# Layer norm statistics of a feed-forward stage: tile sums on VectorE and one float product each, with the row and square buffers held twice

## What was changed

The row sum over the four partition tiles is formed first on VectorE, by a strided reduction from 4 x 256 to 256 elements, once for the mean (after the residual is added) and once for the variance (after the squares). TensorE then needs one plain float32 matmul of 256 columns for each statistic, where it had eight split ones. The splitting of the rows and of the squares falls away: two ScalarE copies and two GpSimd subtractions of 1024 elements for each piece, with the buffers p_hi and p_lo. The buffers h, aux and dev get a place for each of the two pieces, with semaphores of their own, and the loads ahead of the loop and in it are placed anew; the first chunk's two pieces now both stand among the first four of the 16 weight splits.

```diff
-    SUMMED, HIGH, MEAN, CENTRED, SQUARED, VAR, ROOT, SCALED, DONE = 0, 0, 2, 2, 3, 4, 4, 5, 6
+    SUMMED, MEAN, CENTRED, SQUARED, VAR, ROOT, SCALED, DONE = 0, 2, 2, 3, 4, 4, 5, 6
+    ADDED, MEANT, CENTRE, SPREAD = 2, 3, 4, 5
-        h = m.sb("h", [P, KT, PT])
-        aux = m.sb("aux", [P, KT, PT])
+        h = m.sb("h", [P, PIECES, KT, PT])
+        aux = m.sb("aux", [P, PIECES, KT, PT])
-        p_hi, p_lo = (m.sb(f"p_{x}", [P, KT, PT], F32R) for x in ("hi", "lo"))
-        dev = m.sb("dev", [P, PT])
+        dev = m.sb("dev", [P, PIECES, PT])
...
-            def load_after(q, b, hf, p):
+            def load_piece(r, b, hf, p):
                 c = slice(hf * CH + p * PT, hf * CH + (p + 1) * PT)
-                sp.wait_ge(ln_dve, q * DVE_STEPS + 2)
+                sp.wait_ge(ln_dve[1 - p], (r if p else r - 1) * DVE_STEPS + ADDED)
                 load_x(b, c)
-                sp.wait_ge(ln_lo, 2 * q + 2)
-                load_inverse(b, c)
-                sp.wait_ge(y_ready, q + 1)
-                load_att(b, c)
+                sp.wait_ge(ln_dve[p], r * DVE_STEPS)
+                load_inverse(b, c, p)
+                sp.wait_ge(y_ready, PIECES * r + p - 1)
+                load_att(b, c, p)
...
             load_x(0, slice(0, PT))
-            load_att(0, slice(0, PT))
+            load_att(0, slice(0, PT), 0)
+            load_att(0, slice(PT, CH), 1)
             load_weights(range(2))
             sp.wait_ge(packed_ready, 1)
             sp.dma_start(inverse.rearrange(lines, c=P // (B * H)), packed).then_inc(packed_stored, 16)
             sp.wait_ge(packed_stored, 16)
-            load_inverse(0, slice(0, PT))
-            load_weights(range(2, 5))
-            load_after(0, 0, 0, 1)
-            load_weights(range(5, 11))
-            load_after(1, *following(0, 0), 0)
-            load_weights(range(11, 2 * WP))
+            load_inverse(0, slice(0, PT), 0)
+            load_inverse(0, slice(PT, CH), 1)
+            sp.wait_ge(ln_dve[0], ADDED)
+            load_x(0, slice(PT, CH))
+            load_weights(range(2, 10))
+            load_piece(1, *following(0, 0), 0)
+            load_weights(range(10, 2 * WP))
...
         def _(pool):
             def low_parts(hf, p, q):
-                for k, src in ((0, h), (1, aux)):
-                    pool.wait_ge(ln_hi, 2 * q + k + 1)
-                    nc.gpsimd.tensor_tensor(p_lo[:, :, :], src[:, :, :], p_hi[:, :, :].bitcast(FP32), ALU.subtract
-                                            ).then_inc(ln_lo, 1)
...
         def _(act):
-            def high(hf, p, q):
-                act.wait_ge(ln_dve, q * DVE_STEPS + 2)
-                nc.scalar.activation(p_hi[:, :, :], h[:, :, :], ACT.Copy).then_inc(ln_hi, 1)
-
-            def square(hf, p, q):
-                act.wait_ge(ln_dve, q * DVE_STEPS + 3)
-                nc.scalar.activation(aux[:, :, :], h[:, :, :], ACT.Square).then_inc(squared, 1)
-                act.wait_ge(squared, q + 1)
-                nc.scalar.activation(p_hi[:, :, :], aux[:, :, :], ACT.Copy).then_inc(ln_hi, 1)
+            def square(p, r):
+                act.wait_ge(ln_dve[p], r * DVE_STEPS + CENTRE)
+                nc.scalar.activation(aux[:, p, :, :], h[:, p, :, :], ACT.Square).then_inc(squared[p], 1)
...
         def _(dve):
+            def over_tiles(src, to):
+                return nc.vector.tensor_reduce(to, src.rearrange("p k n -> p n k"), AX.X, ALU.add)
+
+            def summed(p, r):
...
+                nc.vector.tensor_tensor(h[:, p, :, :], h[:, p, :, :], xin[:, :, :], ALU.add).then_inc(ln_dve[p], 1)
+                dve.wait_ge(ln_dve[p], s + ADDED)
+                over_tiles(h[:, p, :, :], aux[:, p, 0, :]).then_inc(ln_dve[p], 1)
...
+            def deviation(p, r):
+                dve.wait_ge(squared[p], r + 1)
+                over_tiles(aux[:, p, :, :], dev[:, p, :]).then_inc(ln_dve[p], 1)
...
             split_weights(range(0, 2))
-            summed(0)
+            summed(0, 0)
             split_weights(range(2, 3))
-            centred(0)
+            centred(0, 0)
+            summed(1, 0)
+            deviation(0, 0)
+            centred(1, 0)
+            scaled(0, 0)
+            deviation(1, 0)
             split_weights(range(3, 4))
-            scaled(0)
-            split_weights(range(4, 5))
-            summed(1)
-            split_weights(range(5, 7))
-            centred(1)
-            split_weights(range(7, 9))
-            scaled(1)
-            split_weights(range(9, 2 * WP))
+            scaled(1, 0)
+            split_weights(range(4, 2 * WP))
...
                         for p in at(f, CENTRED):
-                            centred(q + p)
+                            centred(p, n + 1)
+                        for p in at(f, SQUARED):
+                            deviation(p, n + 1)
...
         def _(pe):
-            def statistic(k, q):
-                pe.wait_ge(ln_lo, 2 * q + k + 1)
-                n = 0
-                for part in (p_hi, p_lo):
-                    for t in range(KT):
-                        last = nc.tensor.matmul(stat[:, k, 0:PT], mean_w[:, :], part[:, t, :], start=n == 0,
-                                                stop=n == 2 * KT - 1)
-                        n += 1
-                last.then_inc(ln_stat, 1)
+            def statistic(k, p, r):
+                pe.wait_ge(ln_dve[p], r * DVE_STEPS + (MEANT, SPREAD)[k])
+                nc.tensor.matmul(stat[:, k, 0:PT], mean_f[:, :], (aux[:, p, 0, :], dev[:, p, :])[k], start=True, stop=True
+                                 ).then_inc(ln_stat[p], 1)
...
-            for p in range(PIECES):
-                statistic(0, p)
-                statistic(1, p)
+            for k in range(2):
+                for p in range(PIECES):
+                    statistic(k, p, 0)
```

More of the change, by code:

```diff
@@ L1025, in feed_forward @@
         assert KT * CH == 2 * WF * D
-        mean_w = m.sb("mean_w", [P, P], F32R)
         mean_f = m.sb("mean_f", [P, P])
@@ L1042, in feed_forward @@
         x_loaded = m.sem("x_loaded")
[L1043 to L1050, removed]
+        inverse_loaded = m.sems("inverse_loaded", PIECES)
+        att_loaded = m.sems("att_loaded", PIECES)
+        ln_dve = m.sems("ln_dve", PIECES)
+        ln_stat = m.sems("ln_stat", PIECES)
+        squared = m.sems("squared", PIECES)
+        rooted = m.sems("rooted", PIECES)
         y_hi_ready = m.sem("y_hi_ready")
@@ L1061, in feed_forward @@
         block = m.block()
-        DVE_STEPS = 2 + 1 + 2 + KT
+        DVE_STEPS = SPREAD + 2 + KT
         def raw_piece(k):
@@ L1076, in load_x, with load_inverse, load_att @@
                 sp.dma_start(xin[:, :, :], x[bass.ds(b * D, D), c].rearrange("(k p) n -> p k n", p=P)).then_inc(x_loaded, 16)
[L1078 to L1084, removed]
-            def load_after(q, b, hf, p):
+            def load_inverse(b, c, p):
+                for to, src in by_head(inverse, b, c, aux[:, p, :, :]):
+                    sp.dma_start(to, src).then_inc(inverse_loaded[p], 16)
+            def load_att(b, c, p):
+                sp.dma_start(h[:, p, :, :], att[bass.ds(b * D, D), c].rearrange("(k p) n -> p k n", p=P)
+                             ).then_inc(att_loaded[p], 16)
+            def load_piece(r, b, hf, p):
                 c = slice(hf * CH + p * PT, hf * CH + (p + 1) * PT)
-                sp.wait_ge(ln_dve, q * DVE_STEPS + 2)
+                sp.wait_ge(ln_dve[1 - p], (r if p else r - 1) * DVE_STEPS + ADDED)
                 load_x(b, c)
-                sp.wait_ge(ln_lo, 2 * q + 2)
-                load_inverse(b, c)
-                sp.wait_ge(y_ready, q + 1)
-                load_att(b, c)
+                sp.wait_ge(ln_dve[p], r * DVE_STEPS)
+                load_inverse(b, c, p)
+                sp.wait_ge(y_ready, PIECES * r + p - 1)
+                load_att(b, c, p)
             lines = "r (c n) -> (r c) n"
@@ L1124, in _ @@
                     n = b * NCH + hf
-                    load_after(PIECES * (n + 1), *following(b, hf), 1)
-                    load_after(PIECES * (n + 1) + 1, (b + 1) % B, hf, 0)
+                    load_piece(n + 1, *following(b, hf), 1)
+                    load_piece(n + 2, (b + 1) % B, hf, 0)
                     for t in range(KT):
@@ L1135, in _ @@
             sp.wait_ge(x_loaded, 16 * loads)
-            sp.wait_ge(inverse_loaded, P // DH * 16 * loads)
-            sp.wait_ge(att_loaded, 16 * loads)
+            for p in range(PIECES):
+                sp.wait_ge(inverse_loaded[p], P // DH * 16 * (NCHUNK + 2 - p))
+                sp.wait_ge(att_loaded[p], 16 * (NCHUNK + 2 - p))
         @block.gpsimd
@@ L1141, in low_parts @@
             def low_parts(hf, p, q):
-                for k, src in ((0, h), (1, aux)):
-                    pool.wait_ge(ln_hi, 2 * q + k + 1)
-                    nc.gpsimd.tensor_tensor(p_lo[:, :, :], src[:, :, :], p_hi[:, :, :].bitcast(FP32), ALU.subtract
-                                            ).then_inc(ln_lo, 1)
```

(86 more changed lines are left out.)

## What the kernel has to compute

```python
att_h = att.transpose(0, 2, 1, 3).reshape(Bq, Sq, D_MODEL)
att_h = att_h + q
att_h = _layer_norm(att_h, ln_g, ln_b)
ff = jax.nn.gelu(att_h @ W1.T + b1, approximate=False) @ W2.T + b2
return ff + att_h

def _layer_norm(x, g, b):
    mu = jnp.mean(x, axis=-1, keepdims=True)
    var = jnp.mean((x - mu) ** 2, axis=-1, keepdims=True)
    return (x - mu) * jax.lax.rsqrt(var + LN_EPS) * g + b
```

## Baseline

| | |
|---|---|
| time, median of 3 runs | 3348.37 us (3340.78 to 3348.38) |
| the profiled execution's own time, its span | 3353.22 us, 3351.6 us |
| TensorE busy over the span | 2966.3 us (89%) |
| VectorE busy over the span | 1918.4 us (57%) |
| ScalarE, GpSimd busy over the span | 1326.4 us (40%), 1558.2 us (46%) |
| feed-forward stage, 1205 to 1285 us: TensorE, VectorE busy, granted clock | 15.87 us, 49.09 us, 0.54 |
| feed-forward stage, 1340 to 1500 us: TensorE, VectorE busy, granted clock | 154.78 us, 68.33 us, 1.00 |
| TensorE's waits for g_lo from VectorE, 1330 to 2210 us | 16.2 us in 14 waits, longest 1.3 us |

### One profiled run, no edit

The page is one execution under the profiler, slowest core; times in us unless marked ns, Lnnn a source line. Parts: engine busy times, 40 slices in busy tenths (PEclk is TensorE's granted clock), DMA queues, the critical chain, the costliest instruction groups (busy, mean ns, idle before and its releaser), DMA issues. The chain is left out here.

```text
span 3351.6 us, 43494 instructions
## 1 busy us (share of the span) xinstructions
PE 2966.3 (89%) x15712; PEld 1924.1 (57%) x15712; DVE 1918.4 (57%) x3013; ACT 1326.4 (40%) x2357; POOL 1558.2 (46%) x704
## 2 busy tenths in 40 slices
PE   4999987999999927999999995638999999999947
PEld 3888874545545415878788784534444444444436
DVE  6565645666666435444434343767777777777533
ACT  1222212555555622222222222213666666666611
POOL 3232322566555531222211224446776877866655
PEclk8999995999999968999999997877999999999979
DMA  5565655444444133111111113545242424242059
GB/s 197 192 204 190 207 172 125 115 115 115 113 114 114 39 107 88 45 45 44 51 35 41 51 44 104 179 150 141 55 98 67 99 55 111 55 98 55 17 179 294
DMA packets 237150, 362.17 MB, mean 108 GB/s; under 512 B 19761, under 2 KB 127794, under 8 KB 236978
## 3 DMA queue, kind: packets, MB, share of 16 engines
q1 hardware_dynamic: 207346, 273.76, 29.7%
q0 software_dynamic: 19904, 68.73, 6.7%
q10 hardware_dynamic: 9728, 17.31, 1.5%
HBM read 240.71 MB, written 118.49 MB: 107 GB/s over the span
## 5 line engine op out<-in xcount | busy, mean ns | idle before, releaser
L810 ACT ACTIVATE att_probs<-att_t_bank 128x512 f32<-128x512 f32 (+3 forms) x1792 | 865.9, 555 | 627.8 <-PE att_t_bank L913 622.0
L763 POOL TENSOR_TENSOR att_probs<-att_probs 128x2048 f32<-128x2048 f32 (+1 forms) x224 | 884.7, 3950 | 491.4 <-PE att_acc L931 489.4
L841 DVE TENSOR_REDUCE att_row_max<-att_s_bank 128x1 f32<-128x512 f32 (+3 forms) x1024 | 637.4, 634 | 331.8 <-PE att_s_bank L892 252.7
L892 PE MATMUL att_s_bank<-att_ks,att_qs 96*128 96x512 f32 (+3 forms) x1792 | 727.8, 428 | 64.8 <-DMA att_ks<-scratch_k1l 42.8
L913 PE MATMUL att_t_bank<-att_qs,att_ks 97*128 97x512 f32 (+3 forms) x1792 | 674.3, 397 | 13.3 <-DMA att_qs<-att_neg_max 10.4
L892 PEld LDWEIGHTS att_s_bank<-att_ks,att_qs 96*128 96x128 f32 x1792 | 344.2, 197 | 485.6 <-DVE att_unit_max L841 156.0
L841 DVE TENSOR_REDUCE att_unit_max<-att_s_bank 128x1 f32<-128x512 f32 (+3 forms) x768 | 473.4, 616 | 170.6 <-PE att_s_bank L872 127.8
L931 PE MATMUL att_acc<-att_probs,att_vs 128*32 128x512 f32 (+3 forms) x3584 | 439.1, 562 | 22.5 <-POOL att_probs L750 22.4
L913 PEld LDWEIGHTS att_t_bank<-att_qs,att_ks 97*128 97x128 f32 x1792 | 339.3, 194 | 83.5 <-ACT att_probs L810 36.3
L1286 DVE CAST ffn_g_hi<-ffn_gelu 128x512 fp32r<-128x512 f32 x128 | 85.1, 665 | 355.8 <-ACT ffn_gelu L1199 355.4
L1199 ACT ACTIVATE ffn_gelu<-ffn_hid,ffn_b 128x512 f32<-128x512 f32 x128 | 88.2, 689 | 420.1 <-PE ffn_hid L1319 420.0
(11 more groups left out here) (142 smaller groups left out, 4163.5 us busy)
## 6 DMA issues: line engine op xcount, KB each, us to landing
scratch_v<-proj_full SPq DMA_DIRECT2D x64, 256.0 KB
att_qs<-scratch_q0h SPq DMA_DIRECT2D x64, 256.0 KB, 6.7
att_ks<-scratch_k0h SPq DMA_DIRECT2D x32, 512.0 KB, 9.9
att_vs<-scratch_v SPq DMA_DIRECT2D x32, 512.0 KB, 4.8
scratch_att<-att_att_sb ACTq DMA_DIRECT2D x64, 256.0 KB, 3.5
att_qs<-scratch_q1h SPq DMA_DIRECT2D x64, 256.0 KB, 7.8
att_ks<-scratch_k1h SPq DMA_DIRECT2D x32, 512.0 KB, 10.1
q_raw<-scratch_x POOLq DMA_DIRECT2D x10, 1024.0 KB, 9.8
```

Of the source, the lines that this page charges most:

```text
L763: nc.gpsimd.tensor_tensor(to, to, probs[:, (g + 1) % PROBS, :, 0:w2], ALU.add).then_inc(added, 1)
L810: nc.scalar.activation(probs[:, g % PROBS, h, 0:w], t_bank[:, u % TBANKS, 0:w], ACT.Exp, scale=SCALE).then_inc(exps, 1)
L841: nc.vector.tensor_reduce(to[:, half % 2, h * HT + t:h * HT + t + 1], s_bank[:, i % SBANKS, 0:w], AX.X, ALU.max).then_inc(s_free, 1)
L892: last = nc.tensor.matmul(to[:, 0:w], qs[0:ROWS, n % RING, hf, h, t * P:(t + 1) * P], ks[0:ROWS, n % RING, h, k0:k0 + w], start=True, stop ...
```

## On the chip

The edit saved 0.7% of the run time.

The changed kernel takes 3322.72 us (median of 4 runs, 3320.36 to 3327.3) against 3347.57 us for the kernel before (median of 4 runs, 3340.78 to 3348.38): 24.9 us less, ratio 0.993 with a 95% interval of 0.9913 to 0.9947. The forecast was 3313 us, between 3297 and 3334.

A forecast was written before the change was run, and what follows sets the result against it. The prediction took TensorE to set the pace in the feed-forward loop and VectorE ahead of it. Gains of 15, 10 and 10 us summed to 35 us, giving 3313 us, between 3297 and 3334.

The forecast's parts named there:

- Shorter statistics: Feed-forward loop, TensorE: one float product (about 0.47 us) replaces eight split matmuls (0.95 us), 32 statistics, 15 us gained.
- Ahead of the loop: Before TensorE's first output product: a shorter layer-norm chain closes VectorE's idle gaps, then weight loads set the pace; 10 us gained.
- The wait at slot 1: Each chunk's start: without ScalarE's copy gelu(1) comes earlier, so TensorE's 1.26 us wait for g_lo goes; 8 x 1.26 = 10 us.
- The new reduction: VectorE at a chunk's start: it takes about as long as the add, 1.23 us, so g_lo is ready before TensorE.
- a slow strided reduction: VectorE in the loop: at 8 us instead of 1.23 it holds g_lo, time about 3400 us; slower was given 0.03.

## Looking back

### Why the prediction was right, and which of its terms was wrong

The main cause of the 24.9 us is that TensorE, which sets the pace in the feed-forward loop, has less in its way there: the loop fell from 747.3 to 724.5 us. About 11 us of that are a wait for the low part of gelu(1) that went in seven of the eight chunks, and 12 us are shorter statistics. Ahead of the loop only 1.5 us were gained. The forecast of 3313 us was a sum of three terms, 35 us. Against 15, 10 and 10 us the stage shows 12.0, 10.8 and 1.5 us: two were near, the third was by far too large, and the measured time lay within 3297 to 3334 us because that range was wide enough to hold the miss.

**Shorter statistics, forecast 15 us: the price was right, 12 us arrived.** The forecast took a float product of 256 columns as four split ones, 0.47 us, in place of eight, 0.95 us. In the trace after it costs 0.44 us, and with each float product issued twice two chunks took 3.5 us longer, 0.44 us for each of eight. The saving is thus 0.51 us, 16 us for 32 statistics. At the end of the loop 12.0 us arrive: that is the difference between the changed kernel (724.5 us) and the kernel before with only the wait removed (736.5 us). One pause of TensorE in the changed kernel's loop, with slow matmuls behind it, takes 3.2 us of the rest. Another 1.0 us is lost in the loop's first slot, 8.44 against 7.47 us: the granted clock was still 0.50 from 4 to 6 us after the first output product, where it was 0.98 in the kernel before with only the wait removed. The Trainium skill, "FP8 and Floating Point Precision", section "TensorE Precision Notes", says that true FP32 makes four passes through the array; by that rule, the trace agrees: 0.44 us against 0.12 us for one split matmul of the same columns is 3.7 times as much.

**The wait at slot 1, forecast 10 us: near in size, partly by luck, and half of its cause missed.** TensorE waited about 1.26 us for the low part of gelu(1) in seven of the eight chunks; the forecast counted eight. Each wait cost 1.53 us and not 1.26: matmuls in the flow start 0.23 us apart though each record is 0.39 us long, so the idle time in brackets leaves out some 0.15 us, and the slot behind a wait took 6.54 us instead of 6.42. Seven times 1.53 is 10.7 us: two errors nearly cancelled. The forecast blamed ScalarE's copy of the rows, which stood ahead of gelu(1). With that copy moved behind gelu(1) in the kernel before, the loop fell by 10.8 us; GpSimd's subtraction, which follows the copy, then also started later, after the cast. With the copy left in front, and only GpSimd's first subtraction held back until VectorE had split gelu(1), it fell by 10.3 us as well. So gelu(1) came 1.7 us late, and then VectorE's cast, which takes 0.43 us alone, took 2.15 us, from 1388.87 to 1391.02, because GpSimd ran from 1388.33 to 1390.73. The loss in the second step was as large as in the first, 1.7 us each. Taking away the second alone removed the wait; it left g_lo(1) ready 0.45 us before TensorE took it. That the first alone would do as well is an estimate, by which 0.44 us would be left. The change takes away both at once. The Trainium skill, "SBUF — State Buffer", section "SBUF: two separate sides", says that a VectorE instruction in a two-port mode and a GpSimd instruction take a shared port pair as an exclusive lock for the whole instruction; the trace agrees, as the cast, which began 0.54 us after GpSimd's instruction, ended 0.29 us behind it.

**The new reduction, estimated at 1.23 us: wrong, and nearly costly.** It took 1.98 us. The forecast had left VectorE 1.1 us of slack at slot 1; about 0.1 us was there. With this reduction made twice the wait came back at 1.6 us in each chunk but the first, the loop grew by 16.1 us, 13.1 of them by these waits, and the kernel took 3338.12 us. The forecast's rival, a slow strided reduction that turns the gain into a loss, was therefore the right one to name: by that slack, waits would begin at about 2.1 us for a reduction (an estimate). The second new reduction, that of the squares, and the second piece's mean showed no wait of TensorE in the changed kernel's loop.

**Ahead of the loop, forecast 10 us: this step failed, 1.5 us.** The forecast put VectorE's idle gaps ahead of the loop down to the layer norm's chain through ScalarE, GpSimd and slow matmuls, and held that a shorter chain would let VectorE finish earlier. That reading was at best half the matter: of 33.5 us of such waits in the kernel before only 11.8 us ended with ScalarE or TensorE, and 21.7 us ended with a load, 11.2 of them with one of weights. (A load can itself be late by the chain: that of the rows for the second piece went out at 1240.99 us, when the first piece was done.) The chain did get shorter: these 11.8 us fell to 2.9, and the waits for the layer norm's own loads from 10.5 to 3.6 us, 15.8 us less in all. Two things took this back. VectorE's waits for weight loads rose from 11.2 to 21.1 us, and its busy time there from 57.03 to 61.47 us, mainly by the four added reductions of 1.88 us. Together that leaves the 1.5 us. The order explains the waits: both pieces of the first layer norm now stand among the first four weight splits, so that 12 of 16 splits are left at 1247 us, two buffers feed them, and the loads for the next chunk stand in their midst. With those three loads issued earlier the part ahead of the loop shrank by 4.7 us; without 14 of the weight loads (the kernel then computes with wrong weights) it shrank by 17.0 us, to 72.9 us, at nearly the same busy time of VectorE. The forecast named the loads as what would then set the pace, but didn't count them: seven splits had taken from 1266.22 to 1288.89 us in the kernel before, 3.2 us each. Twelve at that pace from 1247.35 us, where the changed kernel begins them, give 1286.2; the trace shows 1285.9. Where they begin had to be estimated beforehand, but the pace stood in the trace, and with a gain of 1 to 3 us for this term the sum would have come to about 3321 us.

### What to carry to other kernels

Before a shorter chain is booked as a gain, count what else must pass the same engine and at what pace it has been arriving: here 12 splits at 3.2 us each, fed by loads, gave the end to within a microsecond. When a wait is shorter than the delays behind it, look for every delay and not only the first, as removing one of them may be enough. And an engine at 59% busy can have 0.1 us left at the one place where its neighbour comes for its result.

### What the runs showed of the hardware

The strided reduction of 4 x 256 to 256 elements took 1.98 us where an addition of as many elements took 1.23 us. A reduction of the attention stage from 1024 consecutive elements to one took 1.20 us (of type uint32, for the maximum), and those from 512 elements to one 0.68 us: 1.2 and 1.3 ns for each element read against 1.9 ns here. Whether the stride or the number of results costs the difference was not tried.

In its loop the changed kernel paused once, at the turn from one pass of the loop to the next, for a reason that the trace doesn't name:

```profile
1648.01 0.66 PE L1310 MATMUL ffn_hid<-ffn_y_hi,ffn_w_hi 128*128 128x512 f32 x1 [2.21 <-issue]
1648.46 0.63 PE L1310 MATMUL ffn_hid<-ffn_y_hi,ffn_w_lo 128*128 128x512 f32 x1
```

The eight matmuls behind it came at 0.43 us instead of 0.23; the granted clock was 0.53 of full speed from 1648.0 to 1651.4 us, nearly all of it at the lower level of 1.2 GHz, and 1.00 from 1640 to 1645 us, ahead of the pause. Pause and slow matmuls together made this pair of chunks 3.2 us longer than its neighbours (184.66 against 181.47 us). The kernel before had 0.55 to 0.69 us at each of its three such turns. With the three loads ahead of the loop issued earlier the long pause stood at the same turn (2.12 us), with 14 weight loads left out at none, and with the reduction made twice at all three (1.91 to 2.01 us). What decides between these is open.
